# Product with V in the middle of a step, expert tile at its end

**Trace summary.** One profiled execution on the slowest core, in us unless ns is written; L12 is line 12 of the kernel. 1 busy time (PEld: TensorE's weight loads), 2 busy tenths in 40 slices (PEclk: granted clock), 3 DMA queues, 4 the chain that ended last, 5 costly groups with the idle time before them and its releaser, 6 DMA issues.

```text
span 982.7 us, 18319 instructions
## 1 busy us (share of the span) xinstructions
PE 849.1 (86%) x5621; PEld 326.1 (33%) x5621; DVE 744.4 (76%) x849; ACT 689.5 (70%) x1491; POOL 442.3 (45%) x634
## 2 busy tenths in 40 slices
PE   1764979999999899999889899999899899999671
PEld 1551311111233334344334334343333334333111
DVE  7968789999877787777667688787677687877016
ACT  2131248888888788888668688888688688888670
POOL 4444656764344535334615335344635245346310
PEclk9765579999999999999989899999999999999785
DMA  8126534222252624242332524243333523230773
GB/s 282 63 68 197 102 88 133 87 76 63 67 151 68 176 90 130 70 137 84 98 99 81 172 69 129 68 133 90 88 108 99 159 73 113 68 115 10 97 118 107
DMA packets 69761, 103.87 MB, mean 106 GB/s; under 512 B 12655, under 2 KB 47599, under 8 KB 69535
## 3 DMA queue, kind: packets, MB, share of 16 engines
q0 software_dynamic: 22944, 55.77, 20.6%
q1 hardware_dynamic: 43914, 45.03, 15.9%
q10 hardware_dynamic: 2804, 1.85, 0.8%
HBM read 75.30 MB, written 31.02 MB: 108 GB/s over the span
## 4 chain that ended last, share of the span: by engine, by line
issue 36%; POOL 24%; PE 15%; DMA 10%; DVE 9%; SPq 2%; ACT 2%; POOLq 1%; ACTq 0%; DVEq 0%
POOL shared L1533 6%; PE bank L671 6%; DMA shared<-weight_rows,weight_row 5%; PE bank L717 5%; POOL y_rows L1545 4%; POOL shared L1542 3%; DMA y_rows<-shared 2%; POOL VS L1503 2%; PE bank L706 2%; SPq L493 1%; DVE row_max L1318 1%; ACT shared L1059 1%; POOL max_parts L1514 1%; DMA attn_sums<-sums 1%; POOL XP L1568 1%
## 5 line engine op out<-in xcount | busy, mean ns | idle before, releaser
L1318 DVE TENSOR_REDUCE row_max<-bank 128x1 f32<-128x1024 f32 x512 | 614.2, 1220 | 157.1 <-PE bank L671 147.8
L1059 ACT ACTIVATE shared<-bank 128x512 f32<-128x512 f32 x1024 | 541.9, 611 | 108.0 <-PE bank L706 97.0
L671 PE MATMUL bank<-KS,QS 48*128 48x512 bf16 x1024 | 309.5, 398 | 37.2 <-DVE row_max L1318 24.0
L706 PE MATMUL bank<-QS,KS 51*128 51x512 bf16 x1024 | 324.5, 393 | 16.4 <-DMA QS<-max_parts 7.4
L717 PE MATMUL bank<-shared,VS 128*32 128x512 f32 x2048 | 280.5, 620 | 0.7 <-ACT shared L1059 0.7
L671 PEld LDWEIGHTS bank<-KS,QS 48*128 48x128 bf16 x1024 | 62.0, 95 | 311.9 <-DVE row_max L1318 149.0
L1503 POOL COPY VS<-V 128x32 f32<-128x32 f32 x128 | 25.1, 211 | 242.2 <-PE bank L717 242.1
L706 PEld LDWEIGHTS bank<-QS,KS 51*128 51x128 bf16 x1024 | 71.8, 94 | 92.4 <-ACT shared L1059 68.5
L1040 ACT ACTIVATE shared<-bank,shared 128x128 f32<-128x128 f32 x288 | 82.3, 368 | 22.0 <-PE bank L742 22.0
L742 PE MATMUL bank<-shared 128*128 128x128 f32 x576 | 86.5, 295 | 5.7 <-DMA shared<-weight_rows,weight_row 5.7
L1533 POOL DMA_INDIRECT shared<-weight_rows,weight_row x72 | 69.6, 967 | 44.2 <-DMA shared<-weight_rows,weight_row 29.2
(11 more groups left out here) (206 smaller groups left out, 526.8 us busy)
## 6 DMA issues: line engine op xcount, KB each, us to landing
slot_rows<-shared SPq DMA_DIRECT2D x1, 4644.0 KB, 14.5
shared<-slot_rows SPq DMA_DIRECT2D x24, 193.5 KB
attn_sums<-sums SPq DMA_DIRECT2D x128, 32.0 KB
X<-y_rows POOLq DMA_DIRECT2D x2, 2048.0 KB, 19.9
q_parts_rows<-parts SPq DMA_DIRECT2D x24, 128.0 KB, 2.4
QS<-max_parts SPq DMA_DIRECT2D x192, 2.0 KB
work<-attn_sums SPq DMA_DIRECT2D x6, 512.0 KB, 5.9
KS<-k_parts_rows SPq DMA_DIRECT2D x31, 96.0 KB
```

The costliest lines, as they stand in the source:

```text
L671: last = mm(bank[:, 2 * (i % 2) + c, :], QS[rows, q:q + P], KS[rows, k:k + CH], start=True, stop=True)
L706: mm(logits_bank(t, u, wide, steps), KS[rows, k:k + P], QS[rows, q:q + CH], start=True, stop=True).then_inc(tile_ready, 1)
L1059: nc.scalar.activation(probs[:, t % 2, u, :], logits_bank(t, u, wide, steps), ACT.Exp).then_inc(tile_out, 1)
L1318: v_.tensor_reduce(row_max[:, half, n:n + 1], two_banks(2 * (i % 2)), AX_X, ALU.max).then_inc(item_read, 1)
```

**Starting point.**

- median of 3 runs: 984.7 us (981.15 to 988.2)
- the profiled execution: 984.52 us, span 982.7 us
- TensorE, matmul: 849.1 us busy, 86%
- VectorE: 744.4 us, 76%
- ScalarE: 689.5 us, 70%
- GpSimd: 442.3 us, 45%
- granted TensorE clock, mean: 0.917

**Computes.**

```python
xn = layernorm(x)                                # x: 4 x 1024 x 128
# attention: 16 heads of 8 channels over 1024 positions, per batch
Q, K, V = proj(xn + pos_encoding)
attn = softmax(Q @ K.T / scale * scale_matrix)
a = layernorm2(xn + pos_encoding + (attn @ V) @ Wo.T + bo)
# mixture of experts: 8 experts, the best 2 of a token, 128 -> 512 -> 128
f = sum over the two experts of relu(xn @ w1[e] + b1[e]) @ w2[e] + b2[e]
return x + a + f
```

**Change tried.** In the second half of each step, `last_product(t)` moves ahead of the items and logits of heads 2 and 3, and the expert tile moves behind them. So a step that was "items and logits 0, 1; expert tile; items and logits 2, 3; product" becomes "items and logits 0, 1; product; items and logits 2, 3; expert tile". The numbering of the ring's tiles and ScalarE's order follow. ScalarE copies the finished sums of the window before after head 1 of step 0 in place of head 3.

```diff
         def logits_tile(t, u, steps):
-            return t * U + u + sum(step < t or step == t and u >= NC for step in steps)
+            return t * U + u + sum(step < t for step in steps)
         def ffn_tile(k, steps):
-            return steps[k] * U + NC + k
+            return (steps[k] + 1) * U + k
...
+                            last_product(t)
+                            if items:
+                                max_wait(2 * t + 1, w + LEAD, turned=3)
+                            for c in range(NC):
+                                if items:
+                                    max_half(2 * t + 1, ahead_at, c)
+                                logits(w, at, t, NC + c, **form)
                             if t in steps:
                                 n = steps.index(t)
                                 if i is None:
...
                                     results(w, n // 2, i, ahead or n // 2 < IN_WINDOW - 1)
-                            if items:
-                                max_wait(2 * t + 1, w + LEAD, turned=3)
-                            for c in range(NC):
-                                if items:
-                                    max_half(2 * t + 1, ahead_at, c)
-                                logits(w, at, t, NC + c, **form)
-                            last_product(t)
...
-                                if t == 0 and u == U - 1 and not (isinstance(w, int) and w == 0):
+                                if t == 0 and u == NC - 1 and not (isinstance(w, int) and w == 0):
                                     take_sums(w - 1)
...
-                                if t in steps and u == NC - 1:
+                                if t in steps and u == U - 1:
```

**Effect.** The kernel now needs 1.6% more time.

The kernel after took 1001.76 us (median of 4 runs, 999.29 to 1003.51) against 986.19 us before (4 runs): ratio 1.0164, 95% interval [1.0118, 1.021]. The profiled execution took 999.29 us, span 997.5 us (before 984.52 and 982.7), with a mean granted clock of 0.916 (before 0.917). Busy time moved little (PE 856.1, DVE 740.3, ACT 694.2, POOL 442.9 us); most of the loss is in waits.

The account below looks back on a forecast made before the run. TensorE, busy 56.4 of 60 us early and 139.6 of 150 in the expert stage, was taken to set the pace. The terms: 984.7 + 16 + 5 - 2 = 1003.7; predicted 1002 us, range 987 to 1013.

Parts of the forecast that it names:

- a step without expert tiles takes 0.17 to 0.2 us longer: Steps without an expert tile, 96 in windows 0 to 29: product waits for the second Exp, 96 x 0.17 = 16 us.
- covered waits: Windows without expert tiles: the product now covers part of the 5.5 us wait for the turned maxima, 2 us back.
- the same 0.17 us twice in each of the 24 expert windows, 8 us: Windows 6 to 29: 48 steps without an expert tile, each with its product 0.17 us later, part of the 16 us.
- in steps with an expert tile, no difference: Steps with an expert tile: new order is the old one turned, as many ring tiles between reuse, no difference expected.
- 5 us in the last two windows: Last two windows, 16 steps: ScalarE has only two tiles to do beside a product, 0.3 us a step, 5 us.
- The rival, that VectorE's slack would hide the later product: Early steps: VectorE, 55.4 of 60 us, already paces; covered waits come back, 982 us; chance of within 1%: 0.25.

**Why the total was met although its terms for the expert windows were wrong.**

The main cause of the slowdown (1001.76 us against 986.19 us) is that TensorE waits for ScalarE. Three such waits, 5.7 us together before the change between 200 and 880 us, are 24.0 us after it. (A window is eight steps of 128 keys; in windows 6 to 29 six of the eight steps also carry an expert tile, the matmuls of one block for the mixture of experts.) With the product ahead of the second half of a step, the logits of heads 2 and 3 and those of heads 0 and 1 of the next step follow each other, and the product behind them needs the second of these four Exps, just begun. Where there is no expert tile between, that costs 0.2 us a step. With the product put back to the end in steps without expert tiles, windows 1 to 4 and the last two returned to their old times, and the kernel took 982.3 us, as long as the kernel before beside it (982.6). In the 24 windows with expert tiles themselves that edit won next to nothing (26.00 to 25.97 us), as it made a new wait behind the expert tile. There the other cause stands, ScalarE's copy of the turned maxima, which the change brought closer behind the Relus of the expert tile. With that copy moved ahead as well, the kernel took 971.0 us, 11.7 less than the kernel before beside it; in the old order the copy alone wins 4.

Point by point:

- Forecast: a step without expert tiles takes 0.17 to 0.2 us longer, as the product waits for an Exp. Right in mechanism and size: 2.46 us became 2.66 us. The six windows ahead of the expert stage took 5.9 us more, where the forecast came to 6 (8 of waits less 2 of covered waits). That this fits so well is partly luck. The covered wait did come back: for the turned maxima TensorE waited 1.1 us between 205 and 260 us before, and not at all after. But each of windows 1 to 4 lost 1.43 us, not 1.0, for a wait at the window's edge that the next point tells of; windows 0 and 5 made up for it (0.5 us won, 0.7 lost).
- Forecast: the same 0.17 us twice in each of the 24 expert windows, 8 us. Half right. Steps 3 and 4 lost 0.16 us together, but steps 7 and 0 lost 0.42. The term was mis-sized because the ring of three banks has only two between windows: the bank number starts anew with each window, the code waits for one tile more there, and the first logits of the new window waited too (0.32 us at the first and 0.30 us before the weights of the second where window 8 begins). In all 0.58 us a window, 14 us. That the ring is the reason is read from the code and these waits; no run changes it alone.
- Forecast: in steps with an expert tile, no difference, as the order is the old one turned. This failed. The matmuls are a rotation, but ScalarE's copy of the maxima stands at a fixed step, and the rotation put the four Relus of the hidden layer (1.14 us) right ahead of it. The wait for that copy rose from 5.5 to 11.8 us, and step 1 from 3.88 to 4.18 us: 0.30 us in each of 24 windows, 7 us. Shown by moving the copy alone ahead of two Exps: step 1 took 3.57 us and the kernel 988.4 us, 5.7 us above the kernel before beside it in place of 15.6. By the traces the expert windows won 10.2 us by it, more than the 7, as the old order held half of the wait already: there the same move took step 1 to 3.59 us and won 4 us.
- The forecast had no term for waits of the kernel before that fall away in the expert stage. They are 18.4 us (24 x 0.88 = 21.1 us expected from windows without such waits, 2.7 measured). Two waits went. TensorE had waited 5.7 us for expert weights in windows 14 and 22, and those windows took 30.5 and 30.7 us in place of 25.1; after, 26.0 like the others. VectorE waited 1.6 us for the sums of a finished batch, not 9.2, ahead of its next maxima. Both transfers started earlier in their windows, as GpSimd did. GpSimd copies V when a product is done; with the product half a step earlier it did so at 1.88 us of window 8 in place of 3.32, and the loads of the sums, which SyncE issues behind GpSimd's maxima, went out 1.44 us earlier. In window 14 GpSimd issued the load of the weights at 3.41 us in place of 5.34, and the tile that needs them was due at 9.7 in place of 7.6 us; the load takes some 6.2. The old order showed the long weight waits in all three of its traces, the new one in none of four. By windows, 10.9 us of the 18.4 lie in 14 and 22 and 7.8 in 8, 16 and 24, where the sums come due (others nearly cancel); no run undoes one of the two waits alone.
- Forecast: 5 us in the last two windows. The trace has 6.2. The wait is larger than the 0.3 us a step that was estimated: a step of window 30 took 2.65 us in place of 1.96. There it was hidden, in a transfer that the last window waits for anyway (window 30 took 25.4 us, before 27.0). The last window took 57.1 us in place of 49.2, as its steps took 3.74 us with TensorE's clock at half, which the forecast did not have.

So 5.9 + 13.9 + 7.2 - 18.4 + 6.2 = 14.8 us, by which the span grew. The forecast's terms add up to 19 us (16 + 5 - 2; its 96 steps are 95, as window 5 has a tile in its last). From 984.7 us that is 1003.7, and 1002 was named. That this met the 1001.8 us measured is luck: about 13 us of waits not foreseen (7 for the maxima, 6 at window ends) and 18.4 us given back not foreseen nearly cancelled, and the kernel before measured 1.5 us longer by then. The rival, that VectorE's slack would hide the later product, fell: VectorE was busy 51.7 of 60 us there, where it had been busy 55.4.

**What to carry to other kernels.**

When a step's parts are rotated among themselves, list everything that does not rotate with them: a copy bound to a fixed step, a ring that starts anew at a window's edge, an engine off the critical path that starts when the moved part is done (GpSimd, 1.44 us earlier here) and the transfers that it issues. Count, for each consumer, how many tiles and how much other work of the in-order producer lie between it and the tile that it needs; here one Exp too few cost 0.2 us a step without an expert tile. A forecast that meets the total may still be wrong in its parts, so compare by stage, with a clean period of each.

**What the runs showed of the hardware.**

In the last two windows TensorE's clock fell amid short waits and stayed down. In window 30 of the kernel after, with the wait of the product 1.04 us in each step of 2.65 us, the timeline shows:

```profile
923.73 1.06 PE L717 MATMUL bank<-shared,VS 128*32 128x512 f32 x8 [1.04 <-ACT shared L1059]
...
926.38 1.93 PE L717 MATMUL bank<-shared,VS 128*32 128x512 f32 x8 [1.04 <-ACT shared L1059]
```

The same eight matmuls took 1.06 and then 1.93 us, and a step 3.74 us from there on, with waits of 0.83 us. The clock by stretch, kernel after, the last window:

```profile
core 0: us, PE busy (x) PEld busy (x) DVE busy (x) ACT busy (x) POOL busy (x), PEclk, DMA share, GB/s
940.40:966.00 25.60, 20.60 (x85) 2.66 (x86) 4.04 (x2) 14.71 (x29) 3.08 (x1) 0.50 0.75 108
```

A granted clock of 0.50 is the 1.2 GHz level. The waits do not explain the moment of the fall. With the copy of the maxima moved ahead in the expert windows alone, window 30 had seven such waits of 0.95 to 1.04 us, one a step, and its products kept 1.06 to 1.07 us to the end; the slow ones came behind a wait of 4.39 us for a transfer. From there that run too stayed at 3.74 us a step. In the kernel before, which began the last window at half the clock behind a wait of 7.36 us, a step left TensorE hardly a gap, and the clock came back, to a mean of 0.80 over the first 15.5 us:

```profile
core 0: us, PE busy (x) PEld busy (x) DVE busy (x) ACT busy (x) POOL busy (x), PEclk, DMA share, GB/s
933.50:949.00 15.50, 15.22 (x84) 2.78 (x84) 0.00 (x0) 13.79 (x28) 3.19 (x1) 0.80 0.97 122
...
935.00:940.00 5.00, 5.00 (x24) 0.47 (x16) 0.00 (x0) 4.03 (x9) 2.26 (x1) 0.52 0.45 53
940.00:945.00 5.00, 4.85 (x34) 1.08 (x32) 0.00 (x0) 5.00 (x11) 0.00 (x0) 1.00 1.40 175
```

With the product put back in these windows the steps of the last one took 1.96 us again. The Trainium skill, "TensorE: Matmul & The Clock Gate", section "A second HAM failure mode: psum-queue depth-cycling", tells of a kernel whose TensorE pauses briefly and often between groups of matmuls as it cycles through PSUM banks, and whose clock swings between its two levels for it. This trace agrees in part: the clock fell amid short, repeated pauses (1.04 us a step), but in the run with the early copy the same pauses did not bring it down in window 30, and it did not swing: it stayed at 0.50 until the end of the span.
